# Block sparse attention in a decoder kernel: row tiles with keys-by-queries scores, and chosen blocks copied by registers

## The diff under test

All keys are projected at once, and the normalised input h and the keys stand side by side in one array. The ranks are turned into the first token of each chosen block; 48 of these numbers are put into one row as integers. VectorE, ScalarE and GpSimd each take one of the three slots: for each of 16 query blocks they load a number into a register and copy 32 columns of h and keys of both sequences from the place that it holds. The values are projected from the copied h.

The attention then runs in eight groups (quads) of four query blocks. `q_blocks` holds the queries of one group with the channels of a head kept and the others zero, so that 32 rows serve four heads. First the scores are computed with queries on partitions, only for their maxima; the negated maxima are turned by a transpose. Then the scores are computed again with keys on partitions, in four row groups of 32 channels, and a product with the turned maxima is added in the same bank; ScalarE takes the exponential of 96 x 512 numbers at once. The probabilities need no transpose any more. Sums over keys come from products with columns of ones, the weighing writes 32 rows at a time, and VectorE divides after the weighing. The class `NarrowBlocks` holds these loops; the calls of `PackedScores`, the 0/1 matrices, the split into bfloat16 parts and the gather products are gone from this layer.

```diff
+class NarrowBlocks:
...
+    def quad_order(self):
+        maxima = lambda n: [(("scores", n, g), "vector") for g in range(4)]
+        project = lambda what, n: [((what, n), "scalar")] if what in self.projects and n < self.QUADS else []
+        project_out = lambda n: [(("projected", n), "batch" if n % 4 == 3 else "vector")]
+        yield from project("keys", 0) + project("keys", 1) + project("values", 0)
+        yield from maxima(0) + project("values", 1) + maxima(1) + [(("turn", 0), "scalar")]
+        for n in range(self.QUADS):
+            yield from project("keys", n + 2)
+            yield from [(("turn", n + 1), "scalar")] if n + 1 < self.QUADS else []
+            yield from [(("sums", n - 1), "vector"), (("out", n - 1), "vector")] if n else []
+            yield from project("values", n + 2)
+            yield from project_out(n - 2) if n >= 2 else []
+            yield from maxima(n + 2) if n + 2 < self.QUADS else []
+        last = self.QUADS - 1
+        yield from [(("sums", last), "vector"), (("out", last), "vector")]
+        yield from project_out(last - 1) + project_out(last)
...
+    def project_queries(self, pe):
+        c = self.c
+        semaphore, value = self.ln.done(self.norm)
+        for b in range(B):
+            pe.wait_ge(semaphore, value - 1 + b)
+            c.mm(c.bank[4 + b][:, :], c.par("l1a", "wq"),
+                 self.h[:, b * S:(b + 1) * S]).then_inc(self.q_ready.semaphore, 1)
+    def take_queries(self, act):
+        c = self.c
+        for b in range(B):
+            act.wait_ge(*self.q_ready.at(b + 1))
+            c.nc.scalar.activation(self.q[:, b * S:(b + 1) * S], c.bank[4 + b][:, :], ACT.Identity,
+                                   scale=float(8 ** -0.5)).then_inc(self.q_taken.semaphore, 1)
+    def tensor_quads(self, pe):
+        c, K = self.c, self.KEYS
+        def keys(n):
+            self.wait_free(pe, ("keys", n))
+            c.mm(self.ring(("keys", n))[:, 0:4 * K], c.par("l1a", "wk"),
+                 self.h_picked[:, n // 4, self.units(n), :, :].rearrange("p i s j -> p (i s j)")).then_inc(
+                     self.ring_filled.semaphore, 1)
+        def values(n):
+            self.wait_free(pe, ("values", n))
+            for u in range(4):
+                last = c.mm(self.ring(("values", n))[0:K, u * D:(u + 1) * D],
+                            self.h_picked[:, n // 4, 4 * (n % 4) + u, :, :].rearrange("p s j -> p (s j)"),
+                            c.par("l1a", "wv"))
+            last.then_inc(self.ring_filled.semaphore, 1)
+        def maxima(n):
+            if n < 2:
+                pe.wait_ge(self.blocks_by_vector, n + 1)
+            else:
+                pe.wait_ge(self.blocks_by_pool, n - 1)
+            if "keys" in self.projects:
+                self.wait_taken(pe, ("keys", n))
+            for g in range(4):
+                self.wait_free(pe, ("scores", n, g))
+            for u in range(4):
+                for g in range(4):
+                    group = slice(32 * g, 32 * g + 32)
+                    last = c.mm(self.ring(("scores", n, g))[:, u * K:(u + 1) * K], self.q_blocks[group, n, u, :],
+                                self.picked_keys(n, u)[group, :])
+                    if u == 3:
+                        last.then_inc(self.ring_filled.semaphore, 1)
+        def turn_peaks(n):
+            self.wait_taken(pe, ("scores", n, 3))
+            self.wait_free(pe, ("turn", n))
+            for u in range(4):
+                last = c.nc.tensor.transpose(self.ring(("turn", n))[:, u * P:(u + 1) * P],
+                                             self.peaks[:, n % 2, u * P:(u + 1) * P], c.const("ident"))
+            last.then_inc(self.ring_filled.semaphore, 1)
+        def shifted(n):
+            self.wait_taken(pe, ("turn", n))
+            if n:
+                pe.wait_ge(*self.probs_ready.at(4 * n))
+            for u in range(4):
+                for g in range(4):
+                    group = slice(32 * g, 32 * g + 32)
+                    c.mm(c.bank[g][0:K, u * P:(u + 1) * P], self.picked_keys(n, u)[group, :],
+                         self.q_blocks[group, n, u, :], start=(u == 0), stop=False)
+            for g in range(4):
+                group = slice(32 * g, 32 * g + 32)
+                c.mm(c.bank[g][0:K, :], c.const("kept_rows")[group, 0:1].broadcast_to([32, K]),
+                     self.turned[group, n % 2, :], start=False,
+                     stop=True).then_inc(self.shifted_ready.semaphore, 1)
+        def sums(n):
+            pe.wait_ge(*self.probs_ready.at(4 * n + 4))
+            self.wait_free(pe, ("sums", n))
+            for j in range(4):
+                for g in range(4):
+                    probs = self.probs(n, g).rearrange("p (u j q) -> p u j q", j=4, q=BLOCK)
+                    last = c.mm(self.ring(("sums", n))[32 * g:32 * g + 32, 0:P], self.slot_ones[0:K, 32 * j:32 * j + 32],
+                                probs[:, :, j, :], start=(j == 0), stop=(j == 3))
+            last.then_inc(self.ring_filled.semaphore, 1)
+        def weigh(n):
+            self.wait_taken(pe, ("values", n))
+            self.wait_free(pe, ("out", n))
+            for u in range(4):
+                for g in range(4):
+                    group = slice(32 * g, 32 * g + 32)
+                    last = c.mm(self.ring(("out", n))[group, u * P:(u + 1) * P], self.v_picked[0:K, n, u, group],
+                                self.probs(n, g)[:, u * P:(u + 1) * P])
+            last.then_inc(self.ring_filled.semaphore, 1)
+        def project(n):
+            self.wait_taken(pe, ("out", n))
+            self.wait_free(pe, ("projected", n))
+            rows = self.rows[:, n % 2, :].rearrange("p (u j q) -> p u j q", j=4, q=BLOCK)
+            for j in range(4):
+                last = c.mm(self.ring(("projected", n))[:, 0:P], self.wo_slots[:, j, :], rows[:, :, j, :],
+                            start=(j == 0), stop=(j == 3))
+            last.then_inc(self.ring_filled.semaphore, 1)
+        pe.wait_ge(*self.filled.at(3))
+        pe.wait_ge(*self.wo_ready.at(4))
+        if "keys" in self.projects:
+            keys(0)
+            keys(1)
+        values(0)
+        maxima(0)
+        values(1)
+        maxima(1)
+        turn_peaks(0)
+        for n in range(self.QUADS):
+            shifted(n)
+            if n + 2 < self.QUADS and "keys" in self.projects:
+                keys(n + 2)
+            if n + 1 < self.QUADS:
+                turn_peaks(n + 1)
+            if n:
+                sums(n - 1)
+                weigh(n - 1)
+            if n + 2 < self.QUADS:
+                values(n + 2)
+            if n >= 2:
+                project(n - 2)
+            if n + 2 < self.QUADS:
+                maxima(n + 2)
+        sums(self.QUADS - 1)
+        weigh(self.QUADS - 1)
+        project(self.QUADS - 2)
+        project(self.QUADS - 1)
...
+    def scalar_quads(self, act):
+        c, K = self.c, self.KEYS
+        def take(key, out, rows, width):
+            self.wait_filled(act, key)
...
+        def exponentials(n):
+            for g in range(4):
+                act.wait_ge(*self.shifted_ready.at(4 * n + g + 1))
+                if n >= 2 and g == 0:
+                    self.wait_filled(act, ("out", n - 2))
+                c.nc.scalar.activation(self.probs(n, g), c.bank[g][0:K, :],
+                                       ACT.Exp).then_inc(self.probs_ready.semaphore, 1)
+        take_keys(0)
+        take_keys(1)
+        take_values(0)
+        take_values(1)
+        take_turned(0)
+        for n in range(self.QUADS):
+            exponentials(n)
+            if n + 2 < self.QUADS:
+                take_keys(n + 2)
+            if n + 1 < self.QUADS:
+                take_turned(n + 1)
+            if n + 2 < self.QUADS:
+                take_values(n + 2)
+    def lay_queries(self, engine, program, n, ready):
+        shape = [P, 4, 4, BLOCK]
+        q = self.q[:, self.cut(n)].rearrange("p (u q) -> p u q", u=4)
+        keep = self.c.const("slots")
+        program.tensor_tensor(self.q_blocks[:, n, :, :].rearrange("p u (j q) -> p u j q", j=4),
+                              q.unsqueeze(2).broadcast_to(shape), keep.unsqueeze(1).unsqueeze(3).broadcast_to(shape),
+                              ALU.mult).then_inc(ready, 1)
...
+            for g in range(4):
+                key = ("scores", n, g)
+                self.wait_filled(dve, key)
+                at = 32 * g
+                v.tensor_reduce(self.peaks[:, n % 2, at:at + 3 * (P + 1) + 1:P + 1],
+                                self.ring(key)[:, 0:4 * K].rearrange("p (u k) -> p u k", u=4), AX.X, ALU.max,
+                                negate=True).then_inc(taken, 1)
+        def normalise(n):
+            self.wait_filled(dve, ("sums", n))
+            v.reciprocal(self.inverse[:, n % 2, :], self.ring(("sums", n))[:, 0:P]).then_inc(taken, 1)
+            self.wait_taken(dve, ("sums", n))
+            self.wait_filled(dve, ("out", n))
```

(258 more changed lines are left out.)

22 lines of the change are left out of this document (2 added, 20 removed).

## The computation

```python
Q, K, V = heads(x @ W_Q), heads(x @ W_K), heads(x @ W_V)      # x is the normalised input
Qp = Q.reshape(Bx, H, Tr, BM, D).mean(axis=3)
Kp = K.reshape(Bx, H, Tc, BN, D).mean(axis=3)
avg_sc = jnp.einsum('bhid,bhjd->bhij', Qp, Kp).mean(axis=(0, 1))
_, idx = jax.lax.top_k(avg_sc, k)
Ksel, Vsel = Kb[:, :, idx], Vb[:, :, idx]
logits = jnp.einsum('bhtqd,bhtknd->bhtqkn', Qb, Ksel).reshape(Bx, H, Tr, BM, k * BN) * scale
P = jax.nn.softmax(logits, axis=-1)
Ob = jnp.einsum('bhtqs,bhtsd->bhtqd', P, Vsel.reshape(Bx, H, Tr, k * BN, D))
return O @ W_O                                                 # O is Ob with the heads side by side; added to x
```

## The kernel as it stood

| | before |
|---|---|
| median of three runs | 1472.07 us (1466.73 to 1473.71) |
| profiled execution, own time | 1471.13 us |
| its span in the trace | 1469.3 us |
| PE busy | 1357.0 us (92%) |
| DVE / ACT / POOL busy | 777.8 (53%) / 524.4 (36%) / 284.1 (19%) us |
| granted TensorE clock, mean | 0.934 |
| share of PE in the chain that ended last | 85% |

### One profiled run, no edit

One profiled execution on the slowest core, in us unless ns is written; L12 is line 12 of the kernel. 1 busy time (PEld: TensorE's weight loads), 2 busy tenths in 40 slices (PEclk: granted clock), 3 DMA queues, 4 the chain that ended last, 5 costly groups with the idle time before them and its releaser, 6 DMA issues.

```text
span 1469.3 us, 18395 instructions
## 1 busy us (share of the span) xinstructions
PE 1357.0 (92%) x6660; PEld 766.1 (52%) x6660; DVE 777.8 (53%) x2096; ACT 524.4 (36%) x1241; POOL 284.1 (19%) x321
## 2 busy tenths in 40 slices
PE   7999999799999999999999898999999873789999
PEld 5754444478863544446546554444655452545443
DVE  5753333627654633377577554633667398534533
ACT  3353222215434512226436325433355321014233
POOL 0223000305520300000000102399533211000000
PEclk9999999899987999999999968999799956879999
DMA  6000110100000010000000000010200001000010
GB/s 264 1 1 22 43 43 0 46 1 2 1 1 0 1 46 31 21 23 1 2 1 1 2 0 1 25 33 15 115 1 2 0 2 50 0 1 1 29 43 15
DMA packets 8265, 32.62 MB, mean 22 GB/s; under 512 B 1296, under 2 KB 2416, under 8 KB 7536
## 3 DMA queue, kind: packets, MB, share of 16 engines
q1 hardware_dynamic: 8176, 31.45, 6.0%
HBM read 30.66 MB, written 0.52 MB: 21 GB/s over the span
## 4 chain that ended last, share of the span: by engine, by line
PE 85%; issue 6%; DVE 5%; POOL 2%; ACT 1%; DMA 0%; POOLq 0%; SPq 0%; DVEq 0%; ACTq 0%
PE bank L212 78%; PE bank L548 3%; PE bank L731 1%; PE bank L1498 1%; PE bank L575 1%; POOL arena L1102 1%; POOL arena L2854 1%; POOL probs L2858 0%; DVE arena L1643 0%; PE bank L1834 0%; DMA early_params<-in_params_l0a 0%; DVE arena L324 0%; ACT hidden L1952 0%; PE bank L1530 0%; DVE arena L374 0%
## 5 line engine op out<-in xcount | busy, mean ns | idle before, releaser
L212 PE MATMUL bank<-arena 128*128 128x96 f32 (+16 forms) x1980 | 306.8, 414 | 52.5 <-ACT probs L2797 14.3
L2411 DVE TENSOR_TENSOR arena<-arena,bank 128x512 f32<-128x512 f32 (+1 forms) x240 | 160.6, 686 | 286.5 <-PE bank L212 168.0
L212 PE MATMUL bank<-h,expert_weights 128*128 128x512 f32 (+1 forms) x536 | 261.9, 593 | 0.0
L212 PEld LDWEIGHTS bank<-arena 32*128 32x128 f32 (+6 forms) x1980 | 187.3, 181 | 131.8 <-issue 37.6
L212 PE MATMUL bank<-arena,expert_weights 128*128 128x512 f32 (+1 forms) x480 | 237.8, 592 | 0.0
L212 PEld LDWEIGHTS bank<-h,expert_weights 128*128 128x128 f32 (+1 forms) x536 | 99.9, 188 | 123.8 <-issue 119.4
L212 PEld LDWEIGHTS bank<-arena,expert_weights 128*128 128x128 f32 (+1 forms) x480 | 91.0, 190 | 109.3 <-issue 95.2
L2300 ACT ACTIVATE arena<-bank 128x512 f32<-128x512 f32 (+1 forms) x112 | 66.8, 597 | 198.1 <-PE bank L212 198.1
L212 PE MATMUL bank<-scaled_h,expert_weights 128*128 128x512 f32 x168 | 85.8, 592 | 0.0
L863 POOL TENSOR_TENSOR probs<-probs,totals 128x384 f32<-128x384 f32 (+1 forms) x48 | 42.3, 881 | 146.2 <-DVE totals L833 146.0
L2300 ACT ACTIVATE arena<-bank,params_l3f 128x512 f32<-128x512 f32 x64 | 43.4, 688 | 69.0 <-PE bank L212 68.9
(11 more groups left out here) (335 smaller groups left out, 1939.4 us busy)
## 6 DMA issues: line engine op xcount, KB each, us to landing
expert_weights<-in_l0f_experts SPq DMA_DIRECT2D x8, 768.0 KB, 4.1
expert_weights<-in_l1f_experts SPq DMA_DIRECT2D x8, 544.0 KB, 3.6
expert_weights<-in_l2f_experts SPq DMA_DIRECT2D x8, 512.0 KB, 3.4
early_params<-in_dft SPq DMA_DIRECT2D x2, 2048.0 KB, 10.4
expert_weights<-in_l3f_experts SPq DMA_DIRECT2D x8, 512.0 KB, 3.6
early_params<-in_params_l2a SPq DMA_DIRECT2D x1, 2061.5 KB, 10.7
params_l3x<-in_params_l3x SPq DMA_DIRECT2D x1, 1288.5 KB, 13.4
early_params<-in_params_l0x SPq DMA_DIRECT2D x1, 1024.5 KB, 7.1
```

The source lines that it names most:

```text
L212: return self.nc.tensor.matmul(out, lhsT, rhs, start=start, stop=stop, skip_group_check=True)
L2411: v.tensor_tensor(self.slot(k), self.slot(k), other, ALU.mult).then_inc(self.hidden_ready, 1)
```

## A guess before measuring

TensorE was taken as the bound: restart near 303 us, 101 us for eight groups and about 5 more end the stage near 409 instead of 421, 12 to 13 us less, so 1459 us, range 1441 to 1481.

## Measured

The edit saved 3.2% of the run time.

The change made the kernel faster: 1424.08 us, median of four runs (1420.91 to 1427.33), against 1472.89 for the kernel before (median of four, 1466.73 to 1474.08). The ratio is 0.9677 with a 95% interval of 0.9641 to 0.9713, so 48.8 us less. The forecast was 1459.

What follows compares the result with a forecast made beforehand.

Steps and rivals of the forecast that it cites:

- The front: Ranks to first scores: some 46 us of split and gather products removed, small operations and copies added, TensorE restarting near 303.
- Load and copy together: Register load plus copy on each of three engines: one to two 0.69 us copies, so 16 times about 1 us.
- The steps from the ranks to the numbers: A few small VectorE operations added on the path before the register loads: about 2 us.
- A row tile: Attention on TensorE: 12.6 us per group of 128 queries, 101 for eight, against about 89 for the old units.
- the narrow record: TensorE records using 32 rows or 32 columns, 128 per group: 0.07 us each, 9.0 us per group.
- the wide products: Eight TensorE records per group, 512 wide: 1.10 us in all.
- those that fill the array: Twenty full-size TensorE records per group at 0.125 us each: 2.5 us.
- first maxima, waits and tail: Added to the 101 us of eight groups for first maxima, waits on banks and the tail: about 5 us.
- slower case: Load with copy 2 us (32 in all), narrow records 0.085: stage ends near 435, kernel 1486 us; chance of slower 0.20.
- VectorE and ScalarE, under 4 us per group, stay hidden: In the attention groups both engines need under 4 us per group, hidden behind TensorE.
- TensorE idle during the copies: TensorE waits while registers are loaded and blocks copied, 16 times about 1 us, and starts again near 303.

## Review

### Why the forecast had the direction right and the size wrong

The main cause of the 48.8 us: two savings of about the same size. The chosen blocks are copied from places held in registers instead of being gathered by products with 0/1 matrices, which alone took the kernel from 1472.6 to 1445.8 us; and the attention runs in products on different 32-row and 32-column groups of TensorE that go on side by side, 0.028 us per record, so a group of 128 queries takes 8.1 us with its values where the units of the kernel before took 11.3 on average for as many queries (90.1 us for eight), without the values. That took it on to 1424.1.

- **The front would save some 28 us of the time to the first scores (56 us).** Right in kind, too small. TensorE was to start again near 303 us and did so at 293.96. Load and copy together were put at 1 us each, without a row for the load, and took 0.73: 11.5 us for 16 and not 16. The ranks were done at 279.60 and not 282.6, 1.15 of it because the layer began earlier; the rest fits VectorE no longer having other work between the steps of the choice (1.28 us on the projected queries, two operations of 0.69 us for the split of keys and values), which no run tests alone. The steps from the ranks to the numbers took 1.5 us and not 2.
- **A row tile would cost more than the units, 12.6 us per group.** This is the step that failed, in its sign too: the tiles, which also project the values, were to take 106 us where the units took 90, and took 75.5. Its wrong term is the narrow record (32 rows or 32 columns): 0.07 us forecast, 0.028 measured. For 128 records that is 9.0 us forecast and 3.7 measured, 5.3 too many per group, 42 for eight. Two terms fit: 1.07 us for the wide products (1.1 forecast) and 2.6 for those that fill the array (2.5). The 5 us for first maxima, waits and tail were too few: waits of 0.73 us per group make 5.8, start and end 10.7. So 42 too many and 11.5 too few leave the tiles 30.5 us shorter than forecast.
- **Where the 0.07 came from.** It was read from twelve 32-row records in another layer, 0.94 us in all. They mix 128 and 256 columns, and two consecutive products share a row group there, so the row told of another order of the work. The forecast named a slower case, in which the narrow records cost 0.085, but none in which records on different groups overlap; and the sum of that slower case, a stage end near 435 us, leaves out the 5 us that the forecast itself allows (440 with them). The other row at hand had the answer: eight records of 512 columns that go round four row groups took 1.10 us, 0.14 each, in a trace where four full 512-wide records take 1.88, 0.47 each. At that rate 96 or 128 of 512 columns come to 0.026 to 0.034 us.
- **The order of the loops carries it.** With the same products, but four in a row on one row group, the 32 score records took 4.89 us in place of 2.04 at the same granted clock of 0.50, and the kernel 1468.5 us, nearly all of the gain gone: about 21 us by the order itself, the rest in a stretch at a lower clock that came with it. With four in a row on one column group in sums and weighing, 64 records took 4.33 us in place of 1.95, the layer 18.9 us more, and the kernel 1439.0. The Trainium skill, TensorE: Matmul & The Clock Gate, Part 3 (Packing small matmuls), says that small matmuls placed on different tiles of the array run concurrently, and gives 3.07-fold for four tiles of 32 rows and 512 columns. These traces agree in kind: a factor of 2.4 for the row groups at 96 and 128 columns, against an order whose neighbouring groups may still overlap.
- **VectorE and ScalarE, under 4 us per group, stay hidden.** Nearly: they were busy for 3.9 and 3.5 us per group, but of a group's 8.1 us TensorE waits 0.47 for VectorE's addition to x, through a bank that it frees, and 0.26 for VectorE's maxima.
- **TensorE idle during the copies.** It waited 13.1 us for them, the longest wait of the layer. After it the granted clock was 0.50 from 294 to 306 us and 0.78 to 316, at 1.00 from then on; the 5 us allowed for the first maxima, waits and tail did not name this. The first transposes took 1.09 us at the lower level and 0.66 later. Eight groups at 8.1 us are 65 of the 75.5 us from the first values to the end; start and end are the other 10.7.

The rest of the program moved little. From the last addition to x of this layer to the end the profiled executions took 1048.4 us before and 1055.2 after. Most of it is the last expert layer, where the clock was lower for longer in that one execution (0.83 against 0.91 in the same 70 us); the medians, 48.8 us apart, differ little from what the layer saved, 50.3.

### What to carry to other kernels

Before pricing a narrow product from a row of another place, look at what its neighbours use: here four records on four row groups in turn took 0.11 us, about the time of one that fills all 128 rows at 96 columns (0.12 in the kernel before), four in a row on the same group 0.27, and the loop order decides which of the two a kernel gets. When blocks are chosen at run time, price a copy from a register (here 0.63 to 0.73 us, load included, on three engines at once) against a gather by products before anything else; here 48 such copies replaced 264 matmul records and the work that fed them. Divide a saving by stage, from fixed marks such as the layer's input and its addition to x, so that the two halves can be checked apart.

### What the runs showed of the hardware that was not expected

- A register load and a 128 x 128 copy together mostly took 0.73 us on VectorE, 0.66 on GpSimd and 0.63 on ScalarE, half of it or more (0.51, 0.36 and 0.33 us) before the copy started.
- Narrow products that are reordered onto one row group also lost clock: with TensorE busy for 11.2 of 12 us, its granted clock was 0.64, and it held 1.00 only from about 395 us on, where the order that goes round the groups had it from 316 us on. In the group at 351.97 us it fell near the end of the score passes, after 4.46 us without a pause of TensorE: 0.93 up to 356.43 us, 0.50 from there to 360.16. This is one execution, and what sets it, no run here tells apart.
- Four products in a row on one group cost 0.068 us per record at full clock, on row groups as on column groups, and not the 0.12 that the old scores (all rows) and the old weighing (one column group) showed; this stays open.
